# The clamp of the norms on VectorE: a maximum along pairs, moved to the end of each position

## What was changed

The order of VectorE's work inside a position is turned round: the low part of slot k+1 comes first, then the hidden sum and the variance of slot k-1, and the clamp and the inverse of slot k-2 come behind them. The clamp is no longer an elementwise maximum of two tiles: the root is written beside a constant (`root` has a last axis of two, the second column filled once per lane and step), and VectorE reduces each pair by a maximum. The five tiles of constants go away, and 25 small fills on GpSimd take the place of five.

```diff
-            least = [sb(f"least{n}", [P, G], fp32, c) for n in range(STEPS - 1)]
...
-            root = [sb(f"root{l}", [P, G], fp32, c) for l in range(LANES)]
+            root = [sb(f"root{l}", [P, STEPS, G, 2], fp32, c) for l in range(LANES)]
...
-                    nc.scalar.activation(root[l][:, :], norm2[l][:, :], ACT.Sqrt).then_inc(root_done[l], 1)
+                    nc.scalar.activation(root[l][:, s, :, 0], norm2[l][:, :], ACT.Sqrt).then_inc(root_done[l], 1)
...
                     dve.wait_ge(root_done[l], count(n, 6, s + 1))
-                    nc.vector.tensor_tensor(clamped[l][:, :], root[l][:, :], least[s][:, :], ALU.max).then_inc(s_done[l], 1)
+                    nc.vector.tensor_reduce(clamped[l][:, :], root[l][:, s, :, :], AX.X, ALU.max).then_inc(s_done[l], 1)
...
                 def position(i, k):
                     if isinstance(i, int) and (i, k) == (0, 0):
-                        dve.wait_ge(ones_set, 4 + STEPS - 1)
+                        dve.wait_ge(ones_set, 4 + (STEPS - 1) * LANES)
                         low_part(0, 0)
+                    low_part(i, k + 1)
+                    hidden(i, k - 1)
+                    variance(i, k - 1)
                     scale(i, k - 2)
-                    hidden(i, k - 1)
-                    low_part(i, k + 1)
-                    variance(i, k - 1)
                     shifts(i, k - 3)
...
                 for n in range(STEPS - 1):
-                    pool.memset(least[n][:, :], EPS_OF[n] * SHRINK_OF[n]).then_inc(ones_set, 1)
+                    for l in range(LANES):
+                        pool.memset(root[l][:, n, :, 1], EPS_OF[n] * SHRINK_OF[n]).then_inc(ones_set, 1)
```

## The program it belongs to

```python
def _l2norm(x):
    n = jnp.sqrt(jnp.sum(x * x, axis=-1, keepdims=True))
    return x / jnp.maximum(n, EPS)

x = _l2norm(_gcn_conv(node_embedding, W1, b1, src, dst, dinv))
def f(z):
    z1 = _l2norm(_gcn_conv(z, Wf1, bf1, src, dst, dinv))
    return _gcn_conv(z1, Wf2, bf2, src, dst, dinv) + z
k1 = f(x)
k2 = f(x + 0.5 * k1)
k3 = f(x + 0.5 * k2)
k4 = f(x + k3)
x = x + (k1 + 2.0 * k2 + 2.0 * k3 + k4) / 6.0
x = _gcn_conv(x, W2, b2, src, dst, dinv)
# then layernorm(input + x)
```

## The kernel as it stood

| | |
|---|---|
| time, median of three runs | 6156.1 us (6155.24 to 6161.75) |
| profiled execution, its own time | 6152.23 us |
| its span | 6150.6 us |
| granted TensorE clock, mean of the span | 0.872 |
| busy share of the span: TensorE / VectorE / ScalarE / GpSimd | 73% / 66% / 47% / 65% |
| clamps (line 762): first and last start | 57.8 and 3338.3 us |
| 1000 to 3300 us, busy: TensorE / VectorE / ScalarE / GpSimd | 1903.78 / 1681.53 / 1246.63 / 1454.07 us |
| 1000 to 3300 us, granted clock | 0.91 |

### Its profile

One profiled execution on the slowest core, in us unless ns is written; L12 is line 12 of the kernel. 1 busy time (PEld: TensorE's weight loads), 2 busy tenths in 40 slices (PEclk: granted clock), 3 DMA queues, 4 the chain that ended last, 5 costly groups with the idle time before them and its releaser, 6 DMA issues. The chain is left out here.

```text
span 6150.6 us, 115692 instructions
## 1 busy us (share of the span) xinstructions
PE 4470.2 (73%) x26353; PEld 3835.4 (62%) x26353; DVE 4086.0 (66%) x10823; ACT 2916.3 (47%) x10502; POOL 3981.3 (65%) x4416
## 2 busy tenths in 40 slices
PE   5777777888888888888885756566766666655676
PEld 5776677777777777777775655435534544554465
DVE  5666666777777777777774755537946964996355
ACT  3454444555555555555553733355544544333422
POOL 4888887777765555556654655566756756775666
PEclk8888888999999899899997966699999999888977
DMA  2333333222222222222222422244444544554422
GB/s 74 114 107 113 114 112 103 99 98 101 100 103 101 99 100 103 98 101 103 102 100 97 102 69 77 74 148 126 133 138 151 165 146 146 156 153 139 137 73 67
DMA packets 577661, 683.14 MB, mean 111 GB/s; under 512 B 66856, under 2 KB 439867, under 8 KB 577430
## 3 DMA queue, kind: packets, MB, share of 16 engines
q1 hardware_dynamic: 516438, 537.87, 25.4%
q0 software_dynamic: 61120, 144.14, 9.6%
HBM read 254.30 MB, written 428.31 MB: 111 GB/s over the span
## 5 line engine op out<-in xcount | busy, mean ns | idle before, releaser
L673 ACT ACTIVATE square<-U 128x256 f32<-128x256 f32 x1600 | 653.3, 410 | 804.2 <-DVE U L739 575.2
L1245 PE MATMUL AB<-GA,SM 128*128 128x256 f32 (+1 forms) x2000 | 666.8, 419 | 440.4 <-DMA GA<-table_w,idx 182.7
L1250 PE MATMUL AB<-CR,M 128*128 128x256 f32 (+1 forms) x2000 | 685.1, 428 | 395.7 <-ACT CR L1328 383.8
L762 DVE TENSOR_TENSOR clamped<-root,least 128x2 f32<-128x2 f32 x1000 | 578.1, 578 | 553.8 <-ACT root L677 550.1
L1172 POOL DMA_INDIRECT GA<-table_w,idx x600 | 606.2, 1010 | 345.8 <-POOL idx L1169 243.7
L658 ACT CAST HI<-TB 128x512 fp32r<-128x512 f32 x800 | 462.2, 578 | 710.1 <-PE TB L136 702.0
L834 POOL TENSOR_TENSOR WE<-U,S 128x512 f32<-128x512 f32 x400 | 416.5, 1041 | 554.6 <-DVE S L770 495.6
L1245 PEld LDWEIGHTS AB<-GA,SM 128*128 128x128 f32 x2000 | 385.4, 219 | 582.6 <-ACT CR L1328 210.8
L1250 PEld LDWEIGHTS AB<-CR,M 128*128 128x128 f32 x2000 | 366.2, 213 | 599.9 <-ACT CR L1328 567.9
L129 PE MATMUL MB<-nw_hi,LO 128*128 128x256 f32 x2400 | 701.8, 292 | 0.0
L129 PE MATMUL MB<-nw_lo,HI 128*128 128x256 f32 x2400 | 699.7, 292 | 0.0
(11 more groups left out here) (296 smaller groups left out, 14061.7 us busy)
## 6 DMA issues: line engine op xcount, KB each, us to landing
table_w<-WO SPq DMA_DIRECT2D x400, 256.0 KB, 2.0
table_w<-ZT SPq DMA_DIRECT2D x300, 256.0 KB
B<-table_w SPq DMA_DIRECT2D x300, 256.0 KB, 4.4
table_w<-WE SPq DMA_DIRECT2D x200, 256.0 KB, 2.0
table_ws<-WS SPq DMA_DIRECT2D x200, 256.0 KB, 2.0
table_x<-xt SPq DMA_DIRECT2D x200, 132.0 KB, 1.7
table_sx<-XS SPq DMA_DIRECT2D x200, 132.0 KB, 1.7
xt<-in_x_dram SPq DMA_DIRECT2D x200, 128.0 KB, 2.2
```

What stands on the lines that cost most here:

```text
L673: sq = nc.scalar.activation(square[l][:, g, :], of, ACT.Square, scale=SHRINK_OF[s], accum_out=norm2[l][:, g:g + 1])
L762: nc.vector.tensor_tensor(clamped[l][:, :], root[l][:, :], least[s][:, :], ALU.max).then_inc(s_done[l], 1)
L1245: nc.tensor.matmul(AB[v % 2][:, g, 0:w], SM[v % 2][:, g, :], GA[v][:, g, 0:w], start=True, stop=False)
L1250: nc.tensor.matmul(AB[p][:, g, 0:w], M0[p][:, g, :], CR[1 - g][:, 0:w], start=False, stop=True).then_inc(summed, 1)
```

## Timing with the edit

The edit cost 4.8% of the run time.

| | before | after |
|---|---|---|
| time, median of three runs | 6156.1 us | 6449.88 us (6446.4 to 6467.91) |
| ratio, 95% interval | | 1.0482 (1.0451 to 1.0514) |
| profiled execution, its own time / span | 6152.23 / 6150.6 us | 6449.88 / 6448.3 us |
| dense stage, start of the first to start of the last clamp | 3280.5 us | 3577.0 us |
| its granted TensorE clock | 0.89 | 0.87 |

The kernel became slower by 294 us, and the dense stage alone accounts for it: 296.5 us. VectorE did 518 us less work in a stage that took 297 us longer.

The account below looks back on a forecast made before the run. The prediction took VectorE and ScalarE, pacing each other in the dense stage, as the bound. The loop's 3.8 us more in each of 40 iterations, 150 us, was cut to 65 us, giving 6220 us, between 6090 and 6330.

Parts of the forecast that it names:

- the loop: Dense stage, VectorE and ScalarE pacing each other: root, clamp, inverse, hidden sum, squares before; high, low, hidden sum, squares, root after.
- The saving on the clamp: VectorE's clamp, as a maximum along pairs, should cost about what the inverse does: some 0.42 us less, 1000 times.
- The swap on the loop: Dense-stage loop: clamp and inverse (12.0 us) give way to high and low parts (15.8 us): 150 us over 40 iterations.
- taking under half of the sum: Dense stage: 150 us cut to 65 us, for waits on TensorE anyhow and low parts coming earlier for it.
- The late inverse: Dense stage: later inverses leave GpSimd less slack; no size was given for this.
- The way to the other side: Dense stage: TensorE sets the pace, its 147.5 and 109.1 us low-part waits go, about 5920 us; chance of faster 0.30.

## Looking back

### Why the prediction had the direction and missed the size

**The main cause.** The low part of the next slot, put ahead of the hidden sum of the last one, makes the kernel slow: that exchange alone, with the pair clamp (the maximum along pairs) and the inverse at the head of the position in both kernels, took the time from 5839 to 6380 us, 541 us. VectorE then cannot start a hidden sum before ScalarE has copied the next high part, and ScalarE copies that only behind the squares of the slot before, which wait for their hidden sum. Four pieces of work that had run two by two now follow one another; a full turn in the trace of the kernel after is 2.97 us, and one in the old order with the same clamp is 2.15 us. Copying each high part twice gave ScalarE 531 us more work in the stage of the new order and 518 us in that of the old one, and cost 476 and 195 us of time: the high part is on the loop of the new order and for the most part hidden in the old.

**The saving on the clamp: right.** The prediction expected the maximum along pairs to cost about what the inverse does, 166 ns, in place of 582 ns. It takes 149 ns. In the old order that was worth 318 us (6157 to 5839 us), because the clamp was on the loop there; in the new order it is off the loop, and the kernel with the old clamp took 6500 us against 6450 us, a difference that the intervals do not separate.

**The swap on the loop: right in kind, with one piece left out.** The prediction took clamp and inverse off the loop (12.0 us an iteration) and put high and low part on it (15.8 us): 150 us net over 40 iterations. By the runs the pair clamp and the exchange together come to -318 + 541 = 223 us. The pair clamp's gain is 275 us by the same count (16 positions x 0.43 us x 40), and 318 us measured; why it is more stays open. The exchange is by that count 15.8 us less what clamp and inverse still cost once shortened, 16 x (0.15 + 0.17) = 5.1 us: 10.7 us an iteration, 428 us, and 541 us measured. The trace shows what the count left out. At the five positions with a half part, that part belongs to step 0, and ScalarE writes the finished rows of step 5 (`Y`) directly ahead of it (195 of 200 cases). Behind the change these rows are on the loop too, as here in the kernel after (ScalarE and VectorE alone):

```profile
1996.40 0.86 ACT L694 ACTIVATE Y<-R,shift,SL 128x128 f32<-128x128 f32 x2
1997.16 0.35 ACT L655 CAST XH<-TB 128x256 fp32r<-128x256 f32 x1
1997.55 0.42 DVE L718 TENSOR_TENSOR XL<-TB,XH 128x256 fp32r<-128x256 f32 x1 [1.45 <-ACT XH L655]
1997.89 0.87 DVE L732 SCALAR_TENSOR_TENSOR U<-MB,S,bf_bc 128x256 f32<-128x256 f32 x2
...
1998.79 0.42 ACT L672 ACTIVATE square<-U 128x256 f32<-128x256 f32 x1 [1.27 <-DVE U L732]
```

The prediction took a half high and low part at 0.63 us. With `Y` (0.77 us from its start to that of the high part, in the mean) it is 0.77 + 0.35 + 0.42 = 1.54 us. Measured from root to root in the mean of iterations 5 to 34, and with the pair clamp at the head of the position, these five positions took 11.8 us an iteration with the hidden sum first and 16.9 us with the low part first: 5.1 us more, where the count has 1.6 us. The ten positions with full parts took 8.1 us more (30.9 and 39.0 us), where the count has 9.4 us. The granted clock of TensorE in the stage was 0.94 with the hidden sum first and 0.87 with the low part first, a mean between its two levels of 1.2 and 2.4 GHz, so that part of the 541 us may be TensorE working more slowly; no run here separates it, though ScalarE's waits for transpositions fell from 673.9 to 470.3 us.

**The step that failed: taking under half of the sum.** The prediction cut 150 us to 65 us, on the ground that VectorE and ScalarE wait for TensorE anyhow and that TensorE gets its low parts earlier. TensorE did get them earlier: its waits for low parts over the stage fell from 369.2 us before to 131.9 us after. But that gave little back on the loop. ScalarE's waits for hidden sums rose from 801.4 to 1176.7 us and those for transpositions fell only from 704.3 to 638.8 us, together +310 us, beside a stage that grew by 296.5 us. No row gave the discount its size, and the measured 223 us lie above the sum without it. Counted with `Y`, the exchange alone comes to 12.6 + 5 x 1.54 - 5.1 = 15.2 us an iteration, some 610 us by this estimate, and 541 us were measured: about a tenth less, not more than half.

**The late inverse: named, and not priced.** The prediction said that GpSimd has less slack. With clamp and inverse moved from the head to the end of the position, and nothing else, the kernel took 6450 us instead of 6380 us with the low part ahead of the hidden sum, and 5924 us instead of 5839 us with the hidden sum ahead: 70 and 85 us. The prediction put this at nothing. TensorE's waits for rows that GpSimd scales rose from 290.2 to 708.0 us and from 297.8 to 481.0 us over the stage.

**The sum.** 65 us were forecast. The discount hid 85 us (65 to 150), the loop was under-sized by 73 us (150 to 223), and the late inverse adds 70 us: 293 us. That this meets the 294 us measured is no test, because the three runs lead step by step from the kernel before to the kernel after. Taken in another order the parts have other sizes: the new order alone, with the old clamp, cost 342 us, and the pair clamp was then worth some 50 us, which the intervals do not separate from nothing. The time, 6450 us, lies above the range of 6090 to 6330 us.

**The way to the other side** was that TensorE paces the stage, so that the time falls with its waits for low parts. These waits fell from 369.2 to 131.9 us over the stage, and the time rose. (The two waits that the prediction took away, 147.5 and 109.1 us, would lead to 5900 us and not to the 5920 us that it gives.)

### What to carry to other kernels

With engines that each take their work in order, draw the loop that one position closes, engine by engine and with whatever else an engine does between two members of it, before moving an operation: an early piece of work that waits for another engine holds back everything behind it. Take nothing off what a loop gains or loses unless a row shows that something else sets the pace. Test a change of several parts one part at a time: here one part was worth 318 us, and the order that came with it lost 611 us.

### What the runs showed of the hardware

The clamp of two elements a row took up to 1643 ns before, and the same operation 145 ns at its fastest. In the timeline of the kernel before, GpSimd and VectorE (start, length):

```profile
1999.60 1.27 POOL L853 TENSOR_TENSOR WS<-WS,WO 128x512 f32<-128x512 f32 x1 [0.16 <-POOL WO L834]
...
1999.86 1.03 DVE L762 TENSOR_TENSOR clamped<-root,least 128x2 f32<-128x2 f32 x1 [0.61 <-ACT root L677]
...
2009.16 0.16 DVE L762 TENSOR_TENSOR clamped<-root,least 128x2 f32<-128x2 f32 x1 [0.35 <-ACT root L677]
```

The long clamp began inside GpSimd's addition and ended with it (2000.89 and 2000.87 us); the one at 2009.16 us had no GpSimd work beside it. The maximum along pairs, which reads one tile, lay between 141 and 159 ns in all 1000 cases when it stood in the old order, at the head of the position (5839 us). There 713 of the 1000 started inside an addition or a multiplication of GpSimd; of the elementwise clamps before, 718 did, and half of these took 730 ns or more:

```profile
L761 DVE TENSOR_REDUCE clamped<-root x1000: 141/157/159, 57.8 to 3023.5; 128x2 f32<-128x4 f32 x167
```

The Trainium skill, page "SBUF — State Buffer", section "Who interferes with whom", says that a VectorE instruction with two inputs in SBUF contends with a GpSimd instruction that reads SBUF, and that `tensor_reduce` never contends on this chip. Its section "SBUF: two separate sides" says that the one of the two that starts first has the shared ports for its whole length. The traces agree: the clamp that started second took 1.03 us and ended with the addition, the one without GpSimd beside it took 0.16 us, and the reduction at most 159 ns.
